# Reordering the start of an expert stage: attention tables loaded later, panel copies swapped between engines, and unread products in the tail

### What does this kernel compute?

```python
xn = _layernorm(x, axis=-1)
out = x + attn(xn, Wq, Wk, Wv, Wo, W_down_kv, W_up_k, W_up_v) + ffn(xn, Wr, br, W1, b1, W2, b2, ln_w, ln_b)

# attn
latent_kv = (xn @ Wk + xn @ Wv) @ W_down_kv
q, k_rec, v_rec = xn @ Wq, latent_kv @ W_up_k, latent_kv @ W_up_v
scores = clip(q_h @ k_h.T * scale) * exp(-0.0001 * abs(i - j))   # per head
attn = (softmax(clip(scores)) @ v_h) @ Wo

# ffn
topk_vals, topk_idx = top_k(x @ Wr.T + br, 2)
topk_w = softmax(topk_vals)
for e in range(8):
    y = gelu(x @ W1[e].T + b1[e]) @ W2[e].T + b2[e]
    out = out + sum(topk_w * (topk_idx == e)) * y
z = layernorm(out + x) * ln_w + ln_b
```

### What was edited?

The loads of the attention tables are issued behind the stores of the normed tokens; the first split step on GpSimd stands behind gather 6 and no longer behind gather 4; both projections of the last sequence stand behind the values and ahead of the first turn of gathered tokens; VectorE copies the first panel (ahead of the row numbers and the values), and ScalarE the second (ahead of its copy of the first turned tokens, and once the first panel is there); six matrix products of 512 columns, which nobody reads, stand ahead of the last projection. `IDLE[2]` is 0 and used nowhere.

```diff
-        IDLE = (10, 3)
+        IDLE = (10, 3, 0, 6)
...
-        FIRST_SPLIT_AT = 4
+        FIRST_SPLIT_AT = 6
...
             sp.dma_start(rest_sb[:], rest).then_inc(rest_in, 16)
-            sp.dma_start(fold_sb[:], fold).then_inc(fold_in, 16)
-            sp.dma_start(mend_sb[:], mend).then_inc(fold_in, 16)
             sp.dma_start(panels[:], weights).then_inc(weights_in, 16)
             for tiles in (slice(0, TILES // 2), slice(TILES // 2, TILES)):
...
                 sp.dma_start(xn_scr.rearrange("(p t) d -> p t d", t=TILES)[:, tiles, :], xn[:, tiles, :]).then_inc(xn_out, 16)
+            sp.dma_start(fold_sb[:], fold).then_inc(fold_in, 16)
+            sp.dma_start(mend_sb[:], mend).then_inc(fold_in, 16)
...
             values(0)
             values(1)
+            project(B - 1)
...
                 if n < WORK:
                     turn_places(n)
-                if n < 2:
-                    project(B - 1, (n,))
                 if n > 2:
                     widen(n - 1)
...
+                idle_products(IDLE[3])
                 for half in range(2):
                     pe.wait_ge(attnT_ready, 2 * B - 1 + half)
...
-            load_panel(0)
+            act.wait_ge(panel_ready, 1)
+            load_panel(1)
...
             keep_tokens(0)
-            load_panel(1)
             for i in range(1, WORK):
...
                 if i >= 4:
                     v.wait_ge(y_read, i - 3)
-                else:
-
+                elif i >= 2:
                     v.wait_ge(panel_ready, 2)
                 nc.vector.tensor_copy(panel[:, i % 4:i % 4 + 1, :], panels[:, bass.ds(e, 1), :]).then_inc(panel_ready, 1)
 
+            load_panel(0)
             then(nc.vector.tensor_scalar(slot_f[:], parts_b[:, 1, :], 1.0 / P, None, ALU.mult))
```

### What does the profiler show before the change?

One profiled execution on the slowest core, in us unless ns is written; L12 is line 12 of the kernel. 1 busy time (PEld: TensorE's weight loads), 2 busy tenths in 40 slices (PEclk: granted clock), 3 DMA queues, 4 the chain that ended last, 5 costly groups with the idle time before them and its releaser, 6 DMA issues.

```text
span 239.3 us, 4978 instructions
## 1 busy us (share of the span) xinstructions
PE 218.7 (91%) x1656; PEld 118.8 (50%) x1656; DVE 175.7 (73%) x408; ACT 195.5 (82%) x372; POOL 187.6 (78%) x201
## 2 busy tenths in 40 slices
PE   8989699999999999998999899999998999999971
PEld 3945579998999999984321111111111132131211
DVE  1778757868888687785667868677788786878653
ACT  2496789866666666678999899999999999999950
POOL 7660488898888766895999999999899999999700
PEclk9979999999999999999999999999999999999997
DMA  6998015681337746614960136611466001001011
GB/s 189 458 409 370 32 42 198 226 300 50 86 96 216 180 120 150 172 48 130 266 146 22 32 102 182 170 51 29 118 191 161 27 0 48 0 0 48 1 44 51
DMA packets 18765, 30.88 MB, mean 129 GB/s; under 512 B 3104, under 2 KB 15296, under 8 KB 18480
## 3 DMA queue, kind: packets, MB, share of 16 engines
q1 hardware_dynamic: 16128, 25.61, 32.8%
q0 software_dynamic: 2272, 4.66, 8.3%
q10 hardware_dynamic: 336, 0.25, 0.4%
HBM read 13.27 MB, written 4.65 MB: 75 GB/s over the span
## 4 chain that ended last, share of the span: by engine, by line
PE 50%; ACT 23%; issue 9%; DVE 9%; DMA 5%; POOL 2%; SPq 0%; POOLq 0%; DVEq 0%
ACT shared L1062 23%; PE ps L780 13%; PE ps L769 13%; PE ps L863 8%; PE ps L837 5%; DMA shared<-xn_scr,source_i 3%; DVE ps L1324 2%; PE ps L758 2%; DMA x_sb<-x_tiles 2%; DVE qT_sb L1341 2%; PE ps L874 2%; PE ps L680 1%; PE ps L700 1%; POOL x_sb L354 1%; PE ps L635 1%
## 5 line engine op out<-in xcount | busy, mean ns | idle before, releaser
L1062 ACT ACTIVATE shared<-ps 128x1024 f32<-128x1024 f32 x128 | 119.0, 1077 | 3.3 <-DVE ps L1324 2.9
L1324 DVE TENSOR_TENSOR ps<-ps,mend_sb 128x256 f32<-128x256 f32 (+1 forms) x128 | 69.5, 561 | 29.2 <-PE ps L837 27.5
L863 PE MATMUL ps<-shared,v_sb 128*18 128x512 f32 x512 | 67.4, 598 | 0.6 <-ACT shared L1062 0.6
L409 POOL DMA_INDIRECT shared<-xn_scr,source_i x39 | 48.1, 1234 | 23.2 <-DVE source_i L1163 10.2
L1025 ACT ACTIVATE shared<-ps,shared 128x128 f32<-128x128 f32 x156 | 44.5, 368 | 19.2 <-PE ps L769 18.2
L837 PE MATMUL ps<-stacked 64*128 64x512 bf16 x256 | 49.2, 386 | 8.8 <-ACT shared L1062 4.0
L837 PEld LDWEIGHTS ps<-stacked 64*128 64x128 bf16 x256 | 12.2, 93 | 77.3 <-ACT shared L1062 72.0
L1181 DVE COPY shared<-panels 128x1156 f32 x37 | 33.1, 898 | 12.2 <-DVE y_rows L1247 8.4
L769 PE MATMUL ps<-shared 128*128 128x128 f32 x312 | 41.4, 276 | 0.5 <-issue 0.5
L780 PE MATMUL ps<-shared 128*128 128x128 f32 x312 | 41.5, 276 | 0.0
L769 PEld LDWEIGHTS ps<-shared 128*128 128x128 f32 x312 | 38.2, 192 | 1.8 <-issue 1.2
(11 more groups left out here) (182 smaller groups left out, 242.0 us busy)
## 6 DMA issues: line engine op xcount, KB each, us to landing
panels<-weights SPq DMA_DIRECT2D x1, 4624.0 KB, 19.2
stacked<-parts SPq DMA_DIRECT2D x36, 128.0 KB, 3.4
stacked<-early SPq DMA_DIRECT2D x36, 128.0 KB
stacked<-stacked SPq DMA_DIRECT2D x4, 768.0 KB
y_scr<-y_rows SPq DMA_DIRECT2D x19, 128.0 KB
x_sb<-x_tiles SPq DMA_DIRECT2D x4, 256.0 KB, 4.7
xn_scr<-x_sb SPq DMA_DIRECT2D x2, 512.0 KB, 8.5
panels<-x_tiles SPq DMA_DIRECT2D x1, 1024.0 KB
```

The source lines that it names most:

```text
L409: nc.gpsimd.indirect_dma_start(x_rows[:, i % X_SLOTS, :], None, xn_scr, bass.IndirectOffsetOnAxis(ap=source_i[:, i:i + 1], axis=0)).then_i ...
L863: last = nc.tensor.matmul(ps[32 * g:32 * g + 2 * VW, out_bank(round), :], v_flat[:, at:at + 2 * VW], probs_fast[:, duo % DUO_SLOTS, g // 2 ...
L1062: nc.scalar.activation(probs_fast[:, duo % DUO_SLOTS, couple, :, :], ps[:, score_bank(n):score_bank(n) + 2, :], ACT.Exp).then_inc(fast_pro ...
L1324: nc.vector.tensor_tensor(both, both, mend_sb[:, mends].unsqueeze(1).to_broadcast([P, 2, mends.stop - mends.start]), ALU.mult).then_inc(fa ...
```

### How fast was the old version?

| what | value |
|---|---|
| median of 3 runs | 241.37 us (241.28 to 241.71) |
| span of the profiled execution | 239.3 us |
| PE busy | 218.7 us, 91% |
| ACT busy | 195.5 us, 82% |
| POOL busy | 187.6 us, 78% |
| DVE busy | 175.7 us, 73% |
| one panel copy on DVE, L1181, x37, mean | 898 ns |
| copy of half a sequence of values' products, L1187, x2 | 1.28 us in all |
| PE busy in 30 to 46 us | 15.71 of 16 us |
| PE busy in 46 to 56 us | 9.50 of 10 us |
| PE busy in 56 to 108 us | 51.80 of 52 us |
| PE idle just ahead of the last projection (L895) | 2.17 us |
| DMA engines' busy share, 12 to 25 us and 25 to 30 us | 0.86 and 0.08 |

### What was predicted before the run?

TensorE was taken to bound the expert stage, busy 51.80 of 52 us from 56 to 108 us. Gains of 0.3 (start), 0.4 (gather wait) and 0.1 (last projection) sum to 0.8 us, giving 240.6 us, range 239.8 to 241.4.

### Faster or slower?

New time over old: 1.0100, so slower.

The changed kernel takes 244.0 us (median of 4 executions, 243.5 to 245.42) against 241.54 us of the kernel before on the same chip: a ratio of 1.0100, with a 95% interval of 1.0073 to 1.0127. It is slower by about 2.5 us. The profiled execution has a span of 241.9 us, against 239.3 us.

What follows compares the result with a forecast made beforehand.

Steps and rivals of the forecast that it cites:

- The gather's wait: TensorE's 0.50 us wait at 55.51 us: with splits two tiles later, GpSimd issues that gather earlier, winning 0.4 us.
- The start of the expert stage: Ahead of the first expert products: both last-sequence projections fill TensorE's 1.93 us wait for the first gathered tile; 0.3 us net.
- The tail: Last projection: six unread products in TensorE's 2.17 us idle time raise the granted clock; its 0.73 us may shrink by 0.1.
- The table loads: Attention table loads, first read at about 35 us: claimed to move no other wait, DMA share 0.08 after 25 us.
- both larger terms: The 0.3 us net at the expert stage's start and the 0.4 us from TensorE's gather wait at 55.51 us.
- The rival that was given: ScalarE's late second panel delays first tokens some 0.6 us, gather's wait only moves: 241.9 us; no own chance (slower: 0.14).

### Why the prediction of 240.6 us was wrong

**The main cause is that the split steps were moved onto VectorE's panel copies.** A split step is an operation of GpSimd that takes queries or keys apart into bfloat16 parts, one behind every second gather; a panel copy is VectorE's copy of one expert's weights for TensorE; a turn, counted from 0, is TensorE's transpose of a work tile's gathered tokens. The forecast counted the move of the first split step from gather 4 to gather 6 as a gain only: the gather that TensorE waited 0.50 us for at 55.51 us would be issued earlier. It looked at what GpSimd delays on its own queue, and its sum had no term for what GpSimd's subtractions do to VectorE. In the changed kernel a subtraction of 1.16 us falls into a panel copy that has just begun, the copy takes 2.25 us instead of 0.76, and TensorE waits 1.06 us for the panel; a second subtraction falls into a cast, which takes 2.04 us where it took 0.43 before, and TensorE waits 0.44 us more. From turn 13 to turn 25 the changed kernel loses 2.23 us.

With the split steps back at their old places and all else of the change kept, the kernel took 241.56 us, a ratio of 0.9988 to the kernel before, against 1.0100 for the change, and its turn 25 came only 0.09 us later than before although its start was as late as in the changed kernel. With this move alone made in the kernel before, it took 243.14 us, a ratio of 1.0048, and the two waits of 1.06 and 0.44 us were there. So the move alone accounts for about half of the loss, and without it there is none. With the second subtraction for the keys cut to 32 of 512 columns the ratio was 0.9998; in the profile of that kernel the subtraction no longer met the copy, so that it is the length which counts is not shown by its trace.

Collisions as such are not new: the kernel before has a copy of 2.02 us, and the changed kernel two more, of 2.30 us at 42.62 us and of 2.19 us at 50.89 us, which no wait of TensorE for a panel follows. The copy at 62.59 us would have ended at 63.35 us by its usual length, and TensorE was ready for the panel at 63.88 us, so it had about 0.5 us to spare and lost 1.49.

The Trainium skill (GPSIMD Engine Reference, Specifications) says that GpSimd's interfaces to SBUF are shared with VectorE, with contention where a VectorE instruction runs in a two-port mode or has two SBUF inputs. The Trainium skill (VectorE: DVE Perf Modes, Mode 2×_2P) counts a float32 copy from SBUF to SBUF among the instructions that use both read ports. The traces agree: the copy is the instruction that stretches, 0.76 to 2.25 us, while a reduction with one SBUF input that ran beside the same subtraction in the kernel before took its usual 0.68 us.

**The gather's wait did go, but not by the move of the split alone.** The wait of 0.50 us at turn 13 is in none of the later profiles, and so turn 13 caught up 0.67 us, more than the 0.4 us forecast. The gather was indeed issued earlier, at 48.70 us and not at 50.21 us. But with the split steps at their old places, and all else of the change kept, it was issued at 49.41 us and the wait stayed away too, so their move was not needed for it. With ScalarE copying both first panels again another turn waited 0.83 us for its gather, at 42.71 us: such a wait can move to another tile.

**The start of the expert stage was forecast to gain 0.3 us; turn 4 came 1.00 us later.** The forecast saw that ScalarE's copy of the first tokens would be late and that the first wide product, the first expert product of a tile, would follow it (30.67 us, after 30.64 us before). It let the next products catch up at full speed. Instead TensorE idled for 1.05, 0.95 and 0.36 us, the granted clock was 0.54 from 32.29 to 36.03 us, half speed for most of that time, and two groups of eight products took 1.83 and 1.91 us. With unread products in these waits the clock stayed at 1.00, turn 4 came 1.07 us sooner and the kernel took 242.54 us, ratio 1.0026; in its profile 0.14 us of that was left at turn 25. With ScalarE copying both panels again the ratio was 0.9987, and turn 4 came at 36.03 us, although the waits behind VectorE were still there. With only the projections put back the ratio stayed at 1.0079: VectorE's panel copy ahead of the values held the first turn until 29.54 us, and TensorE waited 2.77 us at a stretch. The Trainium skill (TensorE: Matmul & The Clock Gate, What's actually happening) says of the clock that the throttled state is the default and activity releases it; the filled waits agree, with 1.00 from 24 to 46 us.

By itself this start costs the kernel nothing: with the split steps at their old places the clock was lost as well (0.63 from 31 to 34 us), and the kernel was level with the kernel before. A clock at half level at this point was also seen with the old order of panels and projections (eight products took 1.92 us with only the split moved), and over the executions the mean granted clock does not tell the two kernels apart (0.975 to 0.984 after, 0.967 to 0.993 before). Together with the moved split steps it does count. The move alone gave a ratio of 1.0048 and the whole change 1.0100, and with the panels alone put back, the split still moved, it was 0.9987, as low as with the split alone put back. So the two parts cost more together than one by one, and undoing either is enough. Why they do is not shown: with the panels put back the profile still has waits of 0.91 and 0.66 us behind VectorE, and its start is 1.79 us earlier at turn 4.

**The tail was forecast to gain 0.1 us and gained nothing in the profile.** The eight products of the last projection take 1.16 us before and after, with the six unread products well inside the idle time, which shrank from 2.17 to 0.77 us. The clock there is not always full: with the split alone moved, and no unread products, the same eight took 1.78 us. So the products may save some of this in some executions.

**The table loads were rightly left out of the sum.** The DMA engines' share from 25 to 30 us is 0.09 after and 0.08 before (the forecast put this for all time after 25 us, but from 30 to 46 us it is 0.43 and 0.44), and the first products with the tables, on GpSimd at 35.58 us and on VectorE at 37.52 us, follow the work ahead of them without a wait. Up to 25 us the changed kernel's profile is 1.03 us ahead (24.62 us against 25.65 us for the same product), and that goes with the clock rather than with the loads: it stood at about half from 15.5 to 17.4 us before and from 12 to 15.5 us after. With the late loads, and ScalarE copying both first panels again, the slow products of this stretch stood where they did before, and the same product came at 25.80 us.

**The direction was wrong** because both larger terms were worked out as if an engine's time were fixed: the sum had nothing for VectorE's copies under the moved split steps, where 2.23 us were lost, and had 0.3 us of gain for a start that lost 1.00 us. The rival that was given, at 241.9 us, had the late second panel and a wait that moves to another tile, and so the right sign, but it held neither the stretched copies nor the halved clock.

### What carries over to other kernels?

When work of GpSimd is moved in time, look at what VectorE does in the new places: the price is paid by the other engine, and it depends on which instruction is hit and how little slack follows. When an engine that was dry for a while is made dry a little longer, ask whether the clock will hold, and look at the row of the granted clock behind every wait that the change makes longer. A change of several parts is best taken apart by undoing one part at a time, since here the other four parts together came out level without the move of the split; but undoing one part does not give its price, as another undone part came out level too. And look in the profile of such an experiment whether the thing that was changed still meets what it met.

### What did the runs show of the hardware?

A panel copy that a product or subtraction of GpSimd runs into does not simply share its time: in the split steps of the first sequence each copy that was stretched by one ends 0.62 to 0.64 us after that operation's end. In the changed kernel the subtraction ends at 64.21 us and the copy at 64.84 us; in the kernel before, products and subtractions of split steps that end at 54.08, 62.02 and 70.08 us are followed by copies that end at 54.72, 62.64 and 70.70 us. GpSimd's side is not slowed in these: the subtraction that holds the copy in the changed kernel takes 1.16 us, as it does elsewhere. So the copy is held, and loses most where it starts ahead of the subtraction (1.49 us there, where it starts 0.46 us ahead). It is not always so: in the kernel before, a product for a later sequence started at 97.75 us, 0.47 us into a copy. That copy took 0.85 us and ended 1.12 us before the product, which took 1.50 us instead of 1.28. What decides between the two is not shown.

GpSimd's gathers cost a copy little: with the split at its old place, a copy from 63.66 us took 0.76 us beside a gather from 63.41 to 64.54 us, and 0.95 us was seen beside another. Its casts and the copies slow each other: one cast took 1.08 instead of 0.62 us in the changed kernel, beside a copy of 1.16 us.
